# Transposing the normalised tile by DMA from ScalarE's queue in place of TensorE, from chunk 2 on

### Which function is being tuned?

```python
xn = layernorm(x)                               # x: (8, 4096, 1024) f32
k, r = xn @ Wk.T, xn @ Wr.T                     # 1024 -> 1024, v = r
y = wkv_scan(-exp(time_decay), time_first, k, r)
att = (sigmoid(r) * y) @ Wo.T
gate, up = xn @ w_gate.T / 127, xn @ w_up.T / 127   # 1024 -> 3072, int weights
ffn = (silu(gate) * up) @ w_down.T / 127
out = x + att + ffn
```

### Which lines change?

From tile 8 on (chunk 2 and later) the eight matmuls of `tr` and the two copies of `ln_ev` are gone. In their place ScalarE issues one DMA with transpose from `xt` into `xn`, 256 KB in each direction, in the place where it had its copy. TensorE waits for the DMA's semaphores ahead of a chunk's first attention unit, and `ln_xt` waits, before it overwrites an `xt` buffer, for the DMA that read it. Tiles 0 to 7 stay as they were, and the transposes no longer take a turn in the rotation of the PSUM pairs.

```diff
@@ SLOTS
         if 1 <= c0 < NCH - 1:
             SLOTS.append(("kr", G * (c0 + 1) + g0))
-        if c0 + 2 < NCH and g0 % 2 == 1:
-            SLOTS.append(("tr", NT * (c0 + 2) + g0 // 2))
@@ tensor
                 def xn_ready(c):
-                    te.wait_ge(sem["s_ev"], NT * (c + 1))
-                    te.wait_ge(sem["v_ev"], NT * (c + 1))
+                    if c < 2:
+                        te.wait_ge(sem["s_ev"], NT * (c + 1))
+                        te.wait_ge(sem["v_ev"], NT * (c + 1))
+                    else:
+                        for i in range(2):
+                            te.wait_ge(sem[f"xd{i}"], 32 * (c - 1))
@@ tensor, loop over chunks
                             proj("kr", G * (c + 1) + g, c + 1, "t_k", "t_r")
-                        if c + 2 < NCH and g % 2 == 1:
-                            tr(NT * (c + 2) + g // 2)
                         out_unit(8 * c + g)
@@ scalar
                 def ln_xt(l):
-                    if l >= 2:
+                    if l >= 2 * NT + 2:
+                        sc.wait_ge(sem[f"xd{l % 2}"], 16 * (l // 2 - NT))
+                    elif l >= 2:
                         sc.wait_ge(sem["t_tr"], l - 1)
...
+                def ln_flip(l):
+                    c, t = l // NT, l % NT
+                    sc.wait_ge(sem["s_xt"], l + 1)
+                    if t == 0:
+                        sc.wait_ge(sem["t_u"], HG * (c - 1) if c > 2 else 2 * HG)
+                        if c == 2:
+                            sc.wait_ge(sem["t_r"], 2 * G - 1)
+                    sc.dma_start(out=xn[c % 2][:, :, t * D:(t + 1) * D], in_=xt[l % 2],
+                                 transpose=True).then_inc(sem[f"xd{l % 2}"], 16)
@@ scalar, loop over chunks
                         if c + 2 < NCH and g % 2 == 1:
-                            ln_ev(l)
+                            ln_flip(l)
```

More of the change, by code:

```diff
@@ L91, in build_nc @@
         names += [f"xr{i}" for i in range(NXR)] + [f"st{i}" for i in range(NXR)]
-        names += [f"wd{i}" for i in range(8)] + ["wo0", "wo1"]
+        names += [f"wd{i}" for i in range(8)] + ["wo0", "wo1", "xd0", "xd1"]
         for name in names:
```

### What does the profiler show before the change?

The page is one execution under the profiler, slowest core; times in us unless marked ns, Lnnn a source line. Parts: engine busy times, 40 slices in busy tenths (PEclk is TensorE's granted clock), DMA queues, the critical chain, the costliest instruction groups (busy, mean ns, idle before and its releaser), DMA issues.

```text
span 1383.9 us, 18351 instructions; the slowest of 8 cores (1377.6 to 1383.9 us)
## 1 busy us (share of the span) xinstructions
PE 1351.5 (98%) x6400; PEld 619.0 (45%) x6400; DVE 689.2 (50%) x1125; ACT 409.0 (30%) x687; POOL 35.1 (3%) x70
## 2 busy tenths in 40 slices
PE   4999999898999999999999999999999999999999
PEld 2444444343444444444444444444444444444444
DVE  5566666424871178521784128842388314771110
ACT  5545454211431133311332123321233212221100
POOL 0111111000000000000000000000000000000000
PEclk9999999999999999999999999999999999999999
DMA  9799999923434543445334454344533443325411
GB/s 235 139 187 205 193 172 183 203 76 92 131 98 169 169 137 119 122 152 168 122 116 137 149 169 131 107 138 152 167 108 120 151 155 118 112 92 167 152 43 57
DMA packets 65035, 194.15 MB, mean 140 GB/s; under 512 B 7472, under 2 KB 10544, under 8 KB 64816
## 3 DMA queue, kind: packets, MB, share of 16 engines
q1 hardware_dynamic: 55584, 167.81, 36.9%
q0 software_dynamic: 9360, 25.17, 12.7%
HBM read 184.56 MB, written 33.55 MB: 158 GB/s over the span
## 4 chain that ended last, share of the span: by engine, by line
PE 96%; DMA 1%; ACT 1%; DVE 1%; DVEq 1%; issue 0%; SPq 0%; ACTq 0%
PE ps L307 32%; PE ps L311 32%; PE ps_o L325 24%; PE ps_o L332 8%; PE ps L293 1%; DMA x_buf<-x_tm 1%; ACT xt L379 0%; DVEq L478 0%; DVE bnst L476 0%; DVE SAB L511 0%; DVEq L518 0%; ACT enr L401 0%; ACT ek L399 0%; ACT lnv L370 0%; DVE mv L479 0%
## 5 line engine op out<-in xcount | busy, mean ns | idle before, releaser
L307 PE MATMUL ps<-xn,ring 128*128 128x512 bf16 x2048 | 485.6, 380 | 3.1 <-ACT xn L385 3.0
L311 PE MATMUL ps<-xn,ring 128*128 128x512 bf16 x2048 | 484.7, 380 | 0.0
L537 DVE SCALAR_TENSOR_TENSOR h_act<-ps,silu 128x512 bf16<-128x512 f32 x192 | 132.4, 690 | 442.0 <-PE ps L311 427.6
L325 PE MATMUL ps_o<-wd_bf,h_act 128*128 128x512 bf16 x1536 | 346.9, 383 | 0.0
L307 PEld LDWEIGHTS ps<-xn,ring 128*128 128x128 bf16 x2048 | 200.4, 98 | 245.2 <-issue 5.2
L311 PEld LDWEIGHTS ps<-xn,ring 128*128 128x128 bf16 x2048 | 200.6, 98 | 242.7 <-issue 1.7
L408 ACT ACTIVATE silu<-ps 128x512 f32<-128x512 f32 x192 | 114.6, 597 | 453.3 <-PE ps L307 453.0
L325 PEld LDWEIGHTS ps_o<-wd_bf,h_act 128*128 128x128 bf16 x1536 | 150.6, 99 | 179.3 <-issue 6.5
L332 PE MATMUL ps_o<-wo_bf,outp 128*128 128x512 bf16 x512 | 121.0, 379 | 0.0
L390 ACT ACTIVATE den<-den 128x512 f32<-128x512 f32 x64 | 40.3, 630 | 251.9 <-DVE den L525 251.7
L544 DVE TENSOR_TENSOR xres<-xres,ps_o 128x512 f32<-128x512 f32 x64 | 44.0, 688 | 93.6 <-PE ps_o L332 92.6
(11 more groups left out here) (40 smaller groups left out, 399.2 us busy)
## 6 DMA issues: line engine op xcount, KB each, us to landing
ring<-gu_bfd SPq DMA_DIRECT2D x144, 512.0 KB, 3.5
ring<-kr_bfd SPq DMA_DIRECT2D x48, 512.0 KB, 3.8
xres<-x_tm SPq DMA_DIRECT2D x64, 256.0 KB, 4.2
out_tm<-xres SPq DMA_DIRECT2D x64, 256.0 KB, 4.0
x_buf<-x_tm SPq DMA_DIRECT2D x28, 512.0 KB, 5.1
ring<-w_gu POOLq DMA_DIRECT2D x24, 512.0 KB, 12.0
gu_bfd<-ring SPq DMA_DIRECT2D x24, 512.0 KB, 7.7
ring<-w_kr POOLq DMA_DIRECT2D x8, 512.0 KB, 7.8
```

The lines of the kernel that those rows point to most:

```text
L307: ins = te.matmul(bank(kind, idx, 0), w[:, gc * D:(gc + 1) * D], xn[c % 2][:, gc, :], start=(gc == 0), stop=(gc == G - 1))
L311: ins = te.matmul(bank(kind, idx, 1), w[:, C + gc * D:C + (gc + 1) * D], xn[c % 2][:, gc, :], start=(gc == 0), stop=(gc == G - 1))
L325: te.matmul(ps_o[i % 2], h_act[c % 2][:, hg * TC + tt * D:hg * TC + (tt + 1) * D], wd_bf[:, half, hg * 512:(hg + 1) * 512], start=(hg == 0 ...
L537: ve.scalar_tensor_tensor(out=h_act[c % 2][:, hg * TC:(hg + 1) * TC], in0=bank("gu", i, 1), scalar=1.0 / (127.0 * 127.0), in1=silu[i % 3], ...
```

### How fast was the old version?

| what | value |
|---|---|
| median of 3 runs | 1384.52 us (1383.97 to 1384.66) |
| profiled execution | 1385.48 us, span 1383.9 us on the slowest core; cores 1377.6 to 1383.9 us |
| PE busy | 1351.5 us, 98% |
| DVE, ACT busy | 689.2 us (50%), 409.0 us (30%) |
| chain that ended last | PE 96%, DMA 1%, ACT 1%, DVE 1% |
| granted TensorE clock | 0.995 over the span; 0.81 from 326 to 344 us |
| a 256 KB load of `xres`, a 256 KB store of it | 4.2 us, 4.0 us from issue to landing |

### What happened to the run time?

Run time went down by 1.8%.

The changed kernel takes 1359.49 us (1359.37 to 1359.52) where the kernel before took 1384.59 us in the same comparison: a ratio of 0.9819, with an interval of 0.9802 to 0.9836, or 25.1 us.

What follows compares the result with a forecast made beforehand. The prediction took TensorE, busy 98% of the span, to bound the kernel; 9.7 us for 22 transposes plus 8.9 and 7.9 us for two late ones made 26.5 us, or 1358.0 us; it predicted 1358.5 us, range 1354 to 1372 us.

Steps and rivals of the forecast that it cites:

- TensorE bounds the kernel, so what leaves its stream shortens the time: Whole kernel: TensorE is busy 98% of the span and 96% of the last-ending chain; 24 transposes leave it.
- A transpose is worth 0.44 us, the distance between starts: Steady loops: each transpose moves the next unit's start by 0.44 us; 22 of them make 9.7 us.
- The two late tiles cost their wait, a slower transpose and a slower output unit, 16.8 us in all: Two transposes where TensorE arrived before the normalised tile: waits of 5.72 and 4.53 us, costing 8.9 and 7.9 us in all.
- An output unit needs nothing of the late tile, so both waits should vanish: Output units behind the two late transposes: TensorE should go straight on, and both waits vanish with their slow stretches.
- The DMAs need not land before a whole phase is over, and 11.9 us in the tightest place is enough: Chunk 2's last tile is normalised by 302.34 us, needed at 314.24; later chunks have a whole FFN phase in between.
- The price of a plain 256 KB transfer, about 4 us: The 24 added DMAs of 256 KB: plain transfers of that size land in about 4 us.
- Half a microsecond may come back at a later addition to the residual: Chunk 1's loop, where VectorE also waited for the late tile: may give back about half a microsecond.
- If each DMA made TensorE wait for weights, the kernel would be slower: Slow transposing DMAs hold up weight loads: 1 us wait plus 2.4 us each, 82 us, about 1440 us; slower 0.10.

### Why was the prediction right?

The forecast was 1358.5 us and the measured time 1359.5 us. The main cause is that TensorE, busy for 98% of the span, lost two kinds of time in the kernel before. At two tiles it stood waiting, for 5.72 and 4.53 us, until ScalarE had normalised the tile that it was to transpose, and then ran the next output unit at a lower clock; and each of the 24 transposes took a turn of 0.44 us. By the runs, the two stalls are worth 13 to 14 us, and the turns 24 x 0.44 = 10.6 us of the 25.1 us.

- **TensorE bounds the kernel, so what leaves its stream shortens the time.** Right. TensorE's busy time fell from 1351.5 to 1334.7 us and its matmuls from 6400 to 6208; its share of the span stayed at 98%, and no wait is left on the slowest core (core 3) behind the first 40 us.
- **A transpose is worth 0.44 us, the distance between starts.** Right. Over the 19 transposes behind the second stall the kernel gained 8.44 us, 0.44 us each. With the DMA used only from chunk 4 on, 16 tiles, the gain was 6.0 us (3.6 to 8.3) where 7.0 was expected, and 7.08 us in the traces of core 3, counted from behind the second stall. Summing the recorded durations of 219 ns would have given 24 x 8 x 0.219 = 42 us, since overlapping latencies are counted again and again.
- **The two late tiles cost their wait, a slower transpose and a slower output unit, 16.8 us in all.** Right in mechanism and nearly in size. In the traces the stretch with both gave 17.2 us beside its three other transposes. When the changed kernel was made to wait again at the same two places, and nothing else, it took 1373.4 us: 13.9 us came back, where the trace has 9.7 us of waits and 4.4 us in slower output units at a granted clock of 0.65 and 0.75. That is less than in the kernel before, partly because the second wait is shorter in that run (4.01 us against 4.53).
- **An output unit needs nothing of the late tile, so both waits should vanish.** Right, and it reaches further than the forecast said: the order on TensorE was enough, and the way of transposing did not matter for this part. With all transposes on TensorE and only those of tiles 8 and 12 moved behind the output unit, the kernel took 1371.3 us, a ratio of 0.9902 to the kernel before: 13.6 us of the gain came with no DMA at all. The forecast holds because the DMA takes TensorE out of the tile's path, as moving the transpose does.
- **The DMAs need not land before a whole phase is over, and 11.9 us in the tightest place is enough.** Right. The last tile of chunk 2 landed some 6.7 us before its use, and the kernel with the 24 DMAs left out took 1359.3 us against 1359.5 with them. The price of a plain 256 KB transfer, about 4 us, was too low for most of them: they took 6.8 us in the median and up to 14.6 us, but had the time.
- **Half a microsecond may come back at a later addition to the residual.** On core 3 it did not; on core 6 TensorE waits once, 0.5 us, for such an addition in chunk 1's loop.
- **If each DMA made TensorE wait for weights, the kernel would be slower.** This did not happen: no wait of TensorE for weights is in the trace behind the first 40 us.

The gain came to 25.1 us where the sum had 26.5. In the two profiled executions core 3, the slowest in both, gained 25.9 us: 26.9 us behind the first output unit, less 1.0 us ahead of it, where the kernels are the same and such a difference comes and goes. The forecast was worked out from that one core. The eight cores gained from 20.5 to 27.5 us, and their two waits in the kernel before came to between 7.5 and 10.2 us; that a sum from core 3 fits the slowest core's change is helped by luck, since core 3 happens to be the slowest in both.

The Trainium skill, "VectorE: DVE Perf Modes", Rules for kernel authors, advises TensorE for a 128x128 transpose where a PSUM destination is acceptable, and the DMA otherwise. As to the time of the transposes alone this trace agrees, for one tile's eight took TensorE 0.44 us and one DMA 3.4 us at the least. As a choice for this kernel it does not: TensorE's 0.44 us were on the path and the DMA's 3.4 to 14.6 us were not.

### What carries over to other kernels?

When one engine is busy nearly all the time, price an instruction there by the distance between starts, and look separately for the few places where that engine waits: here two waits, with the lower clock behind them, were worth 13 us and more, the 22 transposes at which TensorE did not wait 22 x 0.44 = 9.7 us. Before moving such work to another engine, try it one unit later in the same stream; that alone gave about half of the gain here. A DMA that is slow to land can be free if enough other work stands between its issue and its first reader: here that was 11.4 us at the least, and more where a DMA took longest.

### What did the runs show that was not expected?

Byte for byte, the transposing DMAs took more of the DMA engines than the plain ones of SyncE's queue. By the queue rows of the changed kernel, the new queue (q10) moved 6.29 MB in 2.5% of 1358.0 us, some 185 GB/s over 16 engines, while SyncE's queue (q1) moved 167.81 MB in 39.0%, some 317 GB/s; q10's packets were 6.29 MB / 25344 = 248 bytes, q1's 167.81 MB / 55584, some 3000. The Trainium skill, "Advanced Engine Details and Errata", X-Bar Transpose (TRN2), states that such DMAs are as fast as regular ones, at about 90% of their bandwidth; these rows give 185 / 317 = 58%, so here the measurement differs, as far as the two compare: q1 moves larger packets between HBM and the core; no run here copies the same tile without transposing it.

The issue is not free for ScalarE's queue either: it took 1.25 us in the median, and 7.49 us once, when the second transpose was issued while the first, which took 14.6 us to land, was still under way. The timeline of ACT after shows the queue held, and ScalarE's next instruction behind it:

```profile
262.39 1.50 ACTq L391 DMA_TRANSPOSE xn<-xt  x1
...
266.30 7.49 ACTq L391 DMA_TRANSPOSE xn<-xt  x1
273.90 0.29 ACT L370 ACTIVATE lnv<-mv,eps_t 128x1 f32<-128x1 f32 x1 [7.67 <-issue]
```

That instruction's input came from VectorE at 272.72 us, so the issue put it back by about 1 us. ScalarE was busy for 29% of the span, and with the DMAs left out the kernel was no faster beyond noise, so this cost no time that shows.
